# Layer 0 of the second half of the tokens as a Strassen product, its coded weights stored in DRAM and loaded again

## What was changed

Layer 0 of the second half is done in 8 groups (`NZ = 8`), each for two pairs of feature chunks, as seven Strassen products of 8 matmuls (two chunks by four slices of the contraction) over halves of the contraction, of the features and of the tokens. The weight differences of the first half are stored to `w0_d` in DRAM as they are made; group n is loaded from there, coded, into `zq[n % 2]`. VectorE and GpSimd make two weight sums each per group (`zs`), VectorE four token sums once (`zt`). P1, P5 and P6 are copied out of PSUM by ScalarE, VectorE adds P2, P7 and P3 onto the copies, ScalarE does the ReLUs. GpSimd no longer makes differences in this stage, and it now makes the two weight sums of period 20 that VectorE made. The diff, cut to its core:

```diff
+NZ = 8
+Z_BANK = {"P1": (6, 4), "P6": (6, 4), "P7": (6, 4), "P4": (6, 4), "P5": (0, 0), "P3": (0, 0), "P2": (2, 2)}
 # pe_order, end of the first half
             yield "P6", i
-            yield "l0", 0
+            yield "zP1", 0
             yield "P7", i
-            yield "l0", 1
+            yield "zP5", 0
             yield "P4", i
-            for n in range(2, 32):
-                yield "l0", n
+            for n in range(NZ):
+                if n:
+                    yield "zP1", n
+                    yield "zP5", n
+                for nm in ("P6", "P2", "P7", "P3", "P4"):
+                    yield "z" + nm, n
...
 # TensorE
+        def z_product(nm, n):
+            if nm in ("P5", "P6"):
+                e.wait_ge(r_zs12, 2 * n + (1 if nm == "P5" else 2))
+            elif nm in ("P7", "P3"):
+                e.wait_ge(r_zs34, 2 * n + (1 if nm == "P7" else 2))
+            else:
+                e.wait_ge(d_zq[n % 2], 16 * (n // 2 + 1))
...
+            ps = take(e, key)
+            for a in range(2):
+                for kc in range(4):
...
+                    mm = e.matmul(ps[:, a * 512:a * 512 + 512], lhsT=w, rhs=x,
+                                  start=(kc == 0 and nm in ("P1", "P2", "P5")), stop=(kc == 3),
+                                  skip_group_check=True)
...
 # ScalarE
+                for n in range(NZ):
+                    if n:
+                        z_copy("P1", n)
+                        z_copy("P5", n)
+                    z_copy("P6", n)
+                    z_relu("C11", n)
+                    z_relu("C22", n)
+                    z_relu("C12", n)
+                    z_relu("C21", n)
...
 # VectorE
+        def z_weight_sums(n):
+            q, s = zq[n % 2], zs[n % 2]
+            e.wait_ge(d_zq[n % 2], 16 * (n // 2 + 1))
...
+            else:
+                full(e, ("zP3", n - 2))
+            e.tensor_tensor(s[:, 0], q[:, 2], q[:, 3], op=ALU.add, saturate=False).then_inc(r_zs12, 1)
+            e.wait_ge(r_zs12, 2 * n + 1)
+            e.tensor_tensor(s[:, 1], s[:, 0], q[:, 0], op=ALU.subtract, saturate=False).then_inc(r_zs12, 1)
+
+        def z_add(nm, n):
+            x = {"P2": "P1", "P7": "P5", "P3": "P6"}[nm]
+            key = ("z" + nm, n)
+            emptied(e, ("z" + x, n))
+            full(e, key)
+            xf = ZX[x][:].rearrange("p a t -> p (a t)")
+            e.tensor_tensor(xf, bank(key), xf, op=ALU.add).then_inc(drained[U[key][1]], 1)
+
+        def z_batch(n):
+            kc0, kc1 = sum_batches(1, 0)[n]
+            e.wait_ge(r_z11, n + 1)
+            e.wait_ge(r_z12, n + 1)
+            sum_t1(1, 0, kc0, kc1)
+            e.wait_ge(r_z22, n + 1)
+            sum_t2(1, 0, kc0, kc1)
+            sum_t3(1, 0, kc0, kc1)
+            emptied(e, ("zP4", n))
+            sum_t4(1, 0, kc0, kc1)
...
-                for kc0, kc1 in sum_batches(1, 0):
-                    emptied(e, ("l0", 1, 2 * kc1 - 1))
-                    sum_t1(1, 0, kc0, kc1)
-                    sum_t2(1, 0, kc0, kc1)
-                    sum_t3(1, 0, kc0, kc1)
-                    sum_t4(1, 0, kc0, kc1)
+                for n in range(NZ):
+                    if n + 1 < NZ:
+                        z_weight_sums(n + 1)
+                    if n:
+                        z_batch(n - 1)
+                    z_add("P2", n)
+                    if n == 1:
+                        code(i0)
+                    z_add("P7", n)
+                    z_add("P3", n)
+                    if n == 2:
+                        weight_sums(i0, (0,))
+                    if n == 3:
+                        weight_sums(i0, (1,))
+                z_batch(NZ - 1)
...
+                z_token_sums()        # ahead of the combines of period 19
+                z_weight_sums(0)
...
 # GpSimd
+        def z_weight_sum(nm, n):
+            q, s = zq[n % 2], zs[n % 2]
+            if nm == "S3":
+                e.wait_ge(d_zq[n % 2], 16 * (n // 2 + 1))
...
+                e.tensor_tensor(s[:, 2], q[:, 0], q[:, 2], op=ALU.subtract, saturate=False).then_inc(r_zs34, 1)
+            else:
+                e.wait_ge(r_zs12, 2 * n + 2)
+                e.tensor_tensor(s[:, 3], q[:, 1], s[:, 1], op=ALU.subtract, saturate=False).then_inc(r_zs34, 1)
...
+            if gr:
+                for n in range(1, NZ):
+                    z_weight_sum("S3", n)
+                    z_weight_sum("S4", n)
+                    if n == 3:
+                        weight_sum("S3", i0)
+                    if n == 5:
+                        weight_sum("S4", i0)
...
-            if gr == 0:
-                for n in range(35, 64):
-                    diff0(n)
-                    if n + 3 < 64:
-                        load_k0(n + 3)
...
 # SyncE
+        def store_w0(n):
+            mh, d, a = n // 16, n % 16 // 2, n % 2
+            e.wait_ge(r_w0, n + 1)
+            e.dma_start(w0_d[:, d, mh, :, a, :],
+                        w0[n % 3][:].rearrange("p (h k) n -> p h (k n)", h=2)).then_inc(d_w0s[n % 3], 16)
+
+        def load_z(n):
...
+            else:
+                full(e, ("zP4", n - 2))
+                e.wait_ge(r_zs34, 2 * n - 2)
+            e.dma_start(zq[n % 2][:].rearrange("p q a k n -> p (q a k n)"),
+                        w0_d[:, n].rearrange("p m h a n -> p (m h a n)")).then_inc(d_zq[n % 2], 16)
```

More of the change, by code:

```diff
@@ L86, in sum_batches @@
     return [(k, k + 4) for k in range(0, 16, 4)]
-def l0_chunk(n):
-    return n // 2 + 16 * (n % 2)
+NZ = 8
+Z_BANK = {"P1": (6, 4), "P6": (6, 4), "P7": (6, 4), "P4": (6, 4), "P5": (0, 0), "P3": (0, 0), "P2": (2, 2)}
 def pe_order():
@@ L172, in bank_uses @@
     for what, i in pe_order():
-        if what == "l0":
-            b = 2 * ((3, 3)[i] if i < 2 else (i - 2) % 4)
-            use(("l0", 1, i), b, b + 1)
+        if what[0] == "z":
+            b = Z_BANK[what[1:]][i % 2]
+            use((what, i), b, b + 1)
         else:
@@ L201, in build @@
     h2_d = nc.dram_tensor("h2_d", [128, 3, 16, 512], F16, kind="Internal").ap()
+    w0_d = nc.dram_tensor("w0_d", [128, NZ, 2, 2, 2, 512], FP8, kind="Internal").ap()
     acc_v = acc_d.rearrange("(c p) t -> p c t", p=128)
@@ L281, in build @@
                                  (0, 2048, 22528, 24576, 26624, 28672))}
+    zt = sb("zt_sb", [128, 4, 4, 512], F16, O_KQ)
+    zq = [sb(f"zq{i}", [128, 4, 2, 4, 128], FP8, O_WV + 4096 * i) for i in range(2)]
+    zs = [sb(f"zs{i}", [128, 4, 2, 4, 128], FP8, (O_WV + 8192, O_KQ + 16384)[i]) for i in range(2)]
+    ZX = {"P1": sb("z_x1", [128, 2, 512], F32, O_TMP), "P5": sb("z_x5", [128, 2, 512], F32, O_TMP + 22528),
+          "P6": sb("z_x2", [128, 2, 512], F32, O_TMP + 26624)}
     C = dict(bv=0, bkp=8, bqp=16, psn=24, lng=32, bo=40, s=48, eps=52, eps2=53, hpi=54)
@@ L339, in build @@
     r_t1, r_t2, r_t3, r_t4 = sem("r_t1"), sem("r_t2"), sem("r_t3"), sem("r_t4")
+    d_w0s = [sem(f"d_w0s{i}") for i in range(3)]
+    d_zq = [sem(f"d_zq{i}") for i in range(2)]
+    r_zt, r_zs12, r_zs34 = sem("r_zt"), sem("r_zs12"), sem("r_zs34")
+    r_z11, r_z12, r_z22 = sem("r_z11"), sem("r_z12"), sem("r_z22")
     r_c11, r_c12, r_c22 = sem("r_c11"), sem("r_c12"), sem("r_c22")
@@ L516, in product @@
                 if first and nm == "P1":
-                    if l1 and gr and kc in (0, 14, 15):
-                        emptied(e, ("l0", gr, 2 * kc if kc else 26))
+                    if l1 and gr and kc in (0, 14):
+                        e.wait_ge(r_z11, 8 if kc else 7)
                     elif l1 and not gr and kc == 0:
@@ L524, in product @@
                     if l1 and gr and kc == 0:
-                        emptied(e, ("l0", gr, 31))
+                        if nm == "P3":
+                            e.wait_ge(r_z22, NZ)
+                        else:
+                            emptied(e, ("zP4", NZ - 1))
                     elif not l1:
@@ L541, in product @@
             mm.then_inc(filled[U[key][1]], 1)
+        def z_product(nm, n):
[5 more added lines that the diff above has]
+                e.wait_ge(d_zq[n % 2], 16 * (n // 2 + 1))
+            if n == 0 and nm in ("P5", "P6", "P7", "P4"):
+                e.wait_ge(r_zt, {"P5": 1, "P6": 2, "P7": 3, "P4": 4}[nm])
+            key = ("z" + nm, n)
+            ps = take(e, key)
+            for a in range(2):
+                for kc in range(4):
+                    if nm in ("P1", "P2", "P4"):
+                        w = zq[n % 2][:, {"P1": 0, "P2": 1, "P4": 3}[nm], a, kc, :]
+                    else:
+                        w = zs[n % 2][:, {"P5": 0, "P6": 1, "P7": 2, "P3": 3}[nm], a, kc, :]
+                    if nm in ("P1", "P2", "P3"):
+                        x = xn_t(kc if nm == "P1" else 4 + kc, 3 if nm == "P3" else 2)
+                    else:
+                        x = zt[:, {"P5": 0, "P6": 1, "P7": 2, "P4": 3}[nm], kc, :]
+                    mm = e.matmul(ps[:, a * 512:a * 512 + 512], lhsT=w, rhs=x,
+                                  start=(kc == 0 and nm in ("P1", "P2", "P5")), stop=(kc == 3),
```

(107 more changed lines are left out.)

## The program it belongs to

```python
xn = layernorm(x)
# attention-like part: phases, cumulative sums in chunks of 64, a norm, an output product
a = xn + (norm(retrieved(xn)) @ Wo + bo)
# feed-forward part; k0, k1, k2 are boolean, 2048x4096, 4096x4096, 4096x1024
def dense(k, h): return h @ where(k, 1.0, -1.0)
h = s0 * dense(k0, concat([xn, -xn]))   # so the weight of xn is 2 * (k0_top - k0_bottom)
h = s1 * dense(k1, relu(h) * 2)
h = s2 * dense(k2, relu(h) * 2)
out = x + a + h
```

## The kernel as it stood

| what | value |
| --- | --- |
| time, median of 3 runs | 1630.93 us (1630.79 to 1633.97) |
| profiled execution: span of the slowest core | 1625.7 us |
| spans of the 8 cores in it | 1614.0 to 1625.7 us |
| TensorE busy | 1527.0 us, 94% |
| VectorE busy | 936.1 us, 58% |
| GpSimd busy | 599.5 us, 37% |
| ScalarE busy | 430.1 us, 26% |
| mean granted TensorE clock | 0.980 |

### Profiler output for the unedited kernel

The page is one execution under the profiler, slowest core; times in us unless marked ns, Lnnn a source line. Parts: engine busy times, 40 slices in busy tenths (PEclk is TensorE's granted clock), DMA queues, the critical chain, the costliest instruction groups (busy, mean ns, idle before and its releaser), DMA issues.

```text
span 1625.7 us, 19837 instructions; the slowest of 8 cores (1614.0 to 1625.7 us)
## 1 busy us (share of the span) xinstructions
PE 1527.0 (94%) x7184; PEld 685.2 (42%) x7184; DVE 936.1 (58%) x749; ACT 430.1 (26%) x541; POOL 599.5 (37%) x356
## 2 busy tenths in 40 slices
PE   4899999799896999999999899999999999999899
PEld 1444444344342444444444344444444444444344
DVE  3239999789887543553454752844543553454743
ACT  0247776466510111211211000332211211211000
POOL 3104556545201322322323335785323322323331
PEclk9999999899997999999999999999999999999999
DMA  9942225212043121121133855442121121123852
GB/s 196 156 117 38 42 40 91 45 27 33 27 130 111 55 72 47 61 72 51 57 98 97 243 139 134 77 73 53 62 71 46 62 72 48 60 98 98 249 130 78
DMA packets 72382, 140.33 MB, mean 86 GB/s; under 512 B 5984, under 2 KB 45536, under 8 KB 72160
## 3 DMA queue, kind: packets, MB, share of 16 engines
q1 hardware_dynamic: 44352, 90.81, 17.1%
q0 software_dynamic: 25632, 39.86, 15.4%
q10 hardware_dynamic: 2304, 8.39, 1.3%
HBM read 125.15 MB, written 28.57 MB: 95 GB/s over the span
## 4 chain that ended last, share of the span: by engine, by line
PE 66%; DVE 13%; issue 9%; DMA 8%; ACT 2%; SPq 1%; DVEq 0%; POOL 0%; ACTq 0%; POOLq 0%
PE ps L538 53%; PE ps L435 8%; DVE mem L832 4%; DVE bnd L827 2%; DMA wkp_sb<-w_kp 2%; PE ps L413 2%; DVE n L819 2%; DMA accb<-acc_d 2%; PE ps L405 1%; PE ps L462 1%; DMA wg<-k12t 1%; DMA h_d<-st 1%; DMA accb<-x_fm 1%; DVE wo_sb L850 1%; SPq L1229 1%
## 5 line engine op out<-in xcount | busy, mean ns | idle before, releaser
L538 PE MATMUL ps<-h_sb,wg 128*128 128x512 f16 x1792 | 407.4, 381 | 11.3 <-DVE po L882 10.2
L1140 POOL TENSOR_TENSOR ws<-wg,ws 128x2048 fp8e4<-128x2048 fp8e4 x39 | 149.8, 3840 | 527.8 <-DVE ws L912 527.8
L538 PE MATMUL ps<-t_sb,ws 128*128 128x512 f16 x1280 | 293.6, 383 | 8.2 <-DVE accb L976 8.2
L963 DVE TENSOR_TENSOR X<-ps,X 128x512 f32<-128x512 f32 x96 | 65.7, 684 | 380.7 <-PE ps L538 380.7
L538 PEld LDWEIGHTS ps<-h_sb,wg 128*128 128x128 fp8e4 x1792 | 175.7, 98 | 225.8 <-issue 16.6
L435 PE MATMUL ps<-xn_sb,w 128*128 128x512 f16 x1024 | 231.0, 381 | 7.6 <-POOL w L1092 5.3
L1135 POOL TENSOR_TENSOR ws<-wg 128x2048 fp8e4<-128x2048 fp8e4 x39 | 149.5, 3833 | 134.9 <-DVE wg L899 101.9
L538 PEld LDWEIGHTS ps<-t_sb,ws 128*128 128x128 fp8e4 x1280 | 126.2, 99 | 162.8 <-issue 15.0
L1092 POOL TENSOR_TENSOR w<-k0r 128x1024 fp8e4<-128x1024 fp8e4 x64 | 147.8, 2311 | 71.7 <-DMA k0r<-k0b 60.7
L538 PE MATMUL ps<-t_sb,w 128*128 128x512 f16 x640 | 146.3, 382 | 10.6 <-DVE X L963 7.1
L435 PEld LDWEIGHTS ps<-xn_sb,w 128*128 128x128 fp8e4 x1024 | 98.9, 98 | 134.8 <-issue 20.2
(11 more groups left out here) (106 smaller groups left out, 1360.0 us busy)
## 6 DMA issues: line engine op xcount, KB each, us to landing
wg<-k12t SPq DMA_DIRECT2D x40, 768.0 KB, 4.5
h_d<-st SPq DMA_DIRECT2D x30, 384.0 KB, 2.8
w<-k12t SPq DMA_DIRECT2D x40, 256.0 KB, 4.8
xt<-x_tm SPq DMA_DIRECT2D x16, 512.0 KB, 13.2
k0r<-k0t POOLq DMA_DIRECT2D x64, 128.0 KB, 2.7
k0r<-k0b POOLq DMA_DIRECT2D x64, 128.0 KB, 2.8
acc_d<-ob SPq DMA_DIRECT2D x8, 1024.0 KB, 4.2
accb<-acc_d SPq DMA_DIRECT2D x16, 512.0 KB, 5.9
```

Source lines behind the costliest of these rows:

```text
L538: mm = e.matmul(ps, lhsT=w[:, kc, :], rhs=operand(nm, i, kc), start=(kc == 0 and nm in ("P1", "P2", "P5")), stop=(kc == 15), skip_group_ch ...
L963: e.tensor_tensor(x[:], bank(key), x[:], op=ALU.add).then_inc(drained[U[key][1]], 1)
L1140: e.tensor_tensor(ws[g][:, 2, :], a12, ws[g][:, 0, :], op=ALU.subtract, saturate=False).then_inc(r_s34, 1)
```

## A guess before measuring

TensorE was taken to bound the kernel where the change acts; -17 us for fewer matmuls, +32 us of stalls and +9 us for coding and full sums gave +24 us, less a little for overlap: 1652 us, range 1632 to 1664.

## Measured

The kernel now needs 1.8% more time.

The changed kernel takes 1661.31 us (median of 4 runs, 1660.23 to 1662.28) against 1630.94 us for the one before, a ratio of 1.0182 with a 95% interval of 1.0167 to 1.0197: 30.4 us slower. The profiled execution spans 1659.5 us on its slowest core.

What follows compares the result with a forecast made beforehand.

Steps and rivals of the forecast that it cites:

- the chain that the forecast named: Groups 1 to 6: load, weight sums, token sums, then P2 and P7 adds before P4; 15.6 us against 10.4.
- the gain of 17 us: Layer 0 of the second half: 64 fewer matmuls and no waits for weight differences, 121.0 to about 104 us on TensorE.
- The load, forecast 3.8 us: Load of 512 KB of coded weights for group n+1, starting when P4 of group n-1 is done: about 3.8 us.
- The other sizes of the chain: VectorE per group: two weight sums 2.4 us, four f16 token sums 2.9 us, P2 and P7 adds about 1.25 us each.
- GpSimd blocks VectorE, forecast 4.0 us a group: GpSimd's own two weight sums per group, 2.0 us each, hold up VectorE's sums and add 4.0 us.
- GpSimd's full sums: GpSimd's two full weight sums, 3.8 us each, forecast to add to the stall; with the coding 9 us.
- Stall in total, forecast 41 us (32 and 9): TensorE stalls: 32 us over groups 1 to 6, plus 9 us for coding and GpSimd's two full sums.
- 15.6 less 10.4: Time from P4(n-1) to P4(n) through VectorE's work, less six products on TensorE: about 5.3 us stall per group.
- the coding: Coding the first layer-1 weights, forecast at 1.4 us of added stall.
- The sum: Net change to the kernel: -17 + 32 + 9 = +24 us, before a little was taken off for overlap.
- The way to the other side: GpSimd and VectorE do not block each other, stalls shrink to about 1.3 us, kernel near 1624 us; faster by over 0.2%: 0.16.

## Looking back

### Why the prediction was right, and what it mis-sized

The forecast was 1652 us, in a range of 1632 to 1664, and slower; measured were 1661.31 us. The main cause is the chain that the forecast named: TensorE waits 31.7 us in the new stage for VectorE's add of P7, and 12.6 us more go by at half clock behind these waits. The "stretch" below is layer 0 of the second half, from its first matmul to the first product of layer 1: 121.1 us before, 149.5 us in the changed kernel.

- **What bounds the stretch, and the gain of 17 us.** Right. The forecast was that TensorE bounds the stage and alone would need about 104 us. With VectorE's weight sums moved behind the adds and GpSimd's sums taken out, which leaves work out, the stretch took 104.2 us, and the kernel was 16.6 us faster than before.
- **The chain that uses it up.** Right, and it is the main cause: on VectorE, which works in program order, the weight sums of group n+1 stand ahead of the adds of P2 and P7 of group n. Those sums wait for a load that starts only when P4 of group n-1 is done. The trace of the changed kernel has 31.7 us of TensorE waits, all for the P7 add, in just the groups 1 to 6 that were named. Moving those two sums behind the adds, with all work kept, took the stretch from 149.5 to 119.6 us.
- **The load, forecast 3.8 us.** It landed 3.5 us after issue, and VectorE started its first sum 3.8 us after P4 of group 2 had ended. Right.
- **The other sizes of the chain.** They were right, but two of them stood in no row that the prediction showed: the sums of f16 tokens at 0.7 us, and GpSimd's full sums at 3.8 us. The trace and the page of the kernel before have them:

```profile
1117.09 0.69 DVE L936 TENSOR_TENSOR t_sb<-h_sb 128x1024 f16<-128x1024 f16 x1
...
L1135 POOL TENSOR_TENSOR ws<-wg 128x2048 fp8e4<-128x2048 fp8e4 x39 | 149.5, 3833 | 134.9 <-DVE wg L899 101.9
```

- **GpSimd blocks VectorE, forecast 4.0 us a group.** Right in kind, 3.2 us in size (two instructions stretched by 1.6 us each). With GpSimd's sums of groups 2 to 7 left out the stretch fell to 116.5 us, so this link weighs about as much as the order. The page "SBUF — State Buffer" of the Trainium skill, section "Who interferes with whom", states that a VectorE instruction with two inputs in SBUF contends with a GpSimd instruction that reads SBUF, and that one with at most one such input outside the two-port modes does not; the trace agrees with both: a sum of two SBUF tiles took 2.31 instead of 0.69 us beside a GpSimd sum, and an add from PSUM inside a GpSimd sum took 1.22 us, as the 24 adds do on average.
- **Stall in total, forecast 41 us (32 and 9).** The first step that missed: it was 31.7 us. From the end of one P4 to the start of the next, group 3 took 14.8 us and not 15.6, since VectorE lost 3.2 us and not 4.0 to GpSimd; over six groups that is 5 us. (15.6 less 10.4 is also 5.2, not the 5.3 written.) GpSimd's full sums cost VectorE 3.4 us each and not 3.8, and the coding took 1.3 us: 1 us. The other 3 us are P1s at half clock: while they run, VectorE works on, so each makes the next wait shorter. So the waits of groups 3 and 6 were 3.9 us.
- **What was left out: the clock.** The second miss, and it goes the other way. I had every matmul at 2.4 GHz. Over the P4 behind each of the six waits the granted clock was 0.50 to 0.58; with the P1s behind them that added 12.6 us, of which the 3.3 us of the P1s came back as shorter waits. The page "TensorE: Matmul & The Clock Gate" of the Trainium skill, section "What's actually happening", describes such a gate with just the levels of 1.2 and 2.4 GHz, set by how busy the engine has been; the trace agrees, with 1.00 while it was busy and 0.50 behind the wait.
- **The sum.** In the stretch: 17 us gained, 31.7 us waited, 12.6 us at half clock, a net loss of 27 to 28 us where 24 was forecast. That it came so near is luck in part: 9 us too much for the stalls and 12.6 us missing for the clock nearly cancelled. Then I took "a little off for overlap", to 22 us in all, and that had no row behind it. The other 2 of the 30.4 us lie ahead of the stretch, which starts at 1003.1 us on average over the cores against 1000.1 us before, in one execution each. Storing the coded weights alone, added to the kernel before, gave 1629.35 us and a ratio of 0.995 (0.990 to 1.0001), and the stretch stayed at 121.1 us, so the stores do not explain much; where those 2 us come from stays open.
- **The way to the other side.** It said that without the blocking each stall shrinks to 1.3 us and the kernel ends near 1624 us. Blocking was real, so this way was not taken; but when GpSimd's group sums were left out, the waits on one core shrank to 0.6 to 2.6 us each. The kernel then took 1624.94 us, but that it meets the 1624 us is chance: its fastest execution, 1623.3 us, was 3.3 us below that of the kernel before on the same chip, where 7 us were named.

Three links stood in series in each of groups 1 to 6: the load, the sums stretched by GpSimd, and the order that put both ahead of the adds. TensorE has 10.4 us of other products to cover them. Taking out any one gave nearly the same, 119.6 us (order), 116.5 us (GpSimd) and 116.8 us (load), and that is why none of them can claim a share of its own. What then remained was mostly the weight sums of period 20, which fall into this stretch too; with the order moved, putting VectorE's two of them one group later changed next to nothing (118.9 us). Two of the links together, order and GpSimd, gave all of it, but with work left out: with all work kept, moving the order only undid the loss (ratio 0.9968, 0.9914 to 1.0022), and no kernel faster than the one before was found.

### What to carry to other kernels

When a stage gets fewer matmuls but more adds, walk through the queue of the engine that drains PSUM in program order, and ask of each instruction ahead of a drain what it waits for: preparation for the next group belongs behind the drains of this one. Count an engine's time with the stretches in which another engine locks it out; with the order moved, VectorE kept up in groups 2 and 6, where GpSimd took 3.2 us of it, but not in groups 3 and 5, where the full sums of period 20 came on top. Before trading matmuls for adds, check that the engine that drains has this room: here the trade was worth 17 us in TensorE's own time and lost 30.4 us in the kernel. And price a stall of TensorE higher than its length, by the half-clock matmuls behind it (12.6 us on 31.7 us here).

### What the hardware showed beyond that

- Not every wait costs the clock, and its length alone does not tell. On core 6 of the changed kernel all six waits, 3.6 to 8.0 us, were followed by a P4 of 3.10 to 3.57 us. But with VectorE's weight sums moved behind its adds a wait of 3.79 us on core 1 was followed by 8 matmuls in 1.89 us at a granted clock of 1.00, and with the loads left out a wait of 2.10 us on the same core by 8 in 2.54 us and 8 more in 2.97 us.
- The lock works both ways. GpSimd's sum of 1024 columns takes 2.01 us alone and 3.06 us when it starts within 0.1 us of a VectorE sum of 1.23 us.
- What VectorE loses goes by GpSimd's instruction and not by its own. Beside a GpSimd sum of 1024 columns (2.0 us alone) a VectorE sum of 0.69 us took 2.31 us, and one of 2.28 us took 3.94 us, 1.6 us more each; beside one of 2048 columns (3.83 us alone) a sum of 0.69 us took 4.12 us.
- A VectorE instruction can be shut out for a whole queue of GpSimd instructions: in the kernel before, a sum of 0.69 us took 6.64 us while three GpSimd sums ran back to back for 5.93 us.
